# The root of the next chunk behind all evictions, the packed words loaded sooner, one late root for the result of the quantised layer, and turned tokens first in the router stage

**Profiler page.** The page is one execution under the profiler, slowest core; times in us unless marked ns, Lnnn a source line. Parts: engine busy times, 40 slices in busy tenths (PEclk is TensorE's granted clock), DMA queues, the critical chain, the costliest instruction groups (busy, mean ns, idle before and its releaser), DMA issues. The chain is left out here.

```text
span 3334.2 us, 52360 instructions
## 1 busy us (share of the span) xinstructions
PE 2832.8 (85%) x16808; PEld 1304.5 (39%) x16808; DVE 2030.4 (61%) x4130; ACT 1445.3 (43%) x2105; POOL 931.2 (28%) x1108
## 2 busy tenths in 40 slices
PE   5768888859999999299979999999565999898898
PEld 2323333324444444144423333333233446665343
DVE  5668888844554443233346666665585676765885
ACT  3436666642222232134325555555366115664232
POOL 2422212212233333134321111111375002231762
PEclk8879999989999999699979999999787999999899
DMA  4221211221111200322233222321686216987642
GB/s 144 87 56 42 46 45 42 50 73 26 38 51 48 54 14 13 154 77 90 101 95 75 65 65 70 75 65 43 189 285 229 89 35 234 308 292 254 210 133 101
DMA packets 236778, 347.21 MB, mean 104 GB/s; under 512 B 97511, under 2 KB 131943, under 8 KB 228048
## 3 DMA queue, kind: packets, MB, share of 16 engines
q1 hardware_dynamic: 220256, 307.60, 30.0%
q0 software_dynamic: 15360, 30.26, 3.1%
q10 hardware_dynamic: 1008, 7.34, 0.6%
HBM read 242.78 MB, written 122.16 MB: 109 GB/s over the span
## 5 line engine op out<-in xcount | busy, mean ns | idle before, releaser
L792 DVE TENSOR_REDUCE b_mx<-b_pS 128x1 f32<-128x512 f32 (+3 forms) x1536 | 788.4, 553 | 269.0 <-PE b_pS L675 203.7
L757 ACT ACTIVATE b_pt<-b_pA 128x1024 bf16<-128x1024 f32 (+7 forms) x768 | 580.1, 808 | 522.7 <-PE b_pA L697 516.2
L675 PE MATMUL b_pS<-b_ks,b_qs 96*128 96x512 bf16 (+7 forms) x1536 | 487.7, 340 | 110.4 <-DVE b_mx L792 64.8
L654 POOL TENSOR_SCALAR_AFFINE_SELECT b_pt<-b_pt 128x256 bf16<-128x256 bf16 (+1 forms) x512 | 201.9, 406 | 960.3 <-ACT b_pt L757 960.1
L711 PE MATMUL b_pO<-b_pt,b_vt 128*33 128x512 f32 (+7 forms) x2304 | 382.8, 439 | 0.2
L697 PE MATMUL b_pA<-b_qs,b_ks 97*128 97x512 f16 (+7 forms) x1536 | 370.8, 327 | 3.6 <-ACT b_pt L757 3.5
L2204 PE MATMUL m_pG<-m_xT,we 128*128 128x512 f16 x1536 | 344.1, 381 | 7.2 <-DMA m_xT<-xnt 7.2
L1289 PE MATMUL d_pG<-d_xT,Wg 128*128 128x512 bf16 x1408 | 314.7, 382 | 20.4 <-DVE d_xT L1451 19.7
L675 PEld LDWEIGHTS b_pS<-b_ks,b_qs 96*128 96x128 bf16 (+1 forms) x1536 | 148.2, 97 | 457.3 <-DVE b_mx L792 339.6
L1301 PE MATMUL d_pY<-Wd,d_hT 128*128 128x512 f16 x1056 | 232.8, 379 | 5.0 <-POOL d_hT L1382 5.0
L679 PE MATMUL b_pS<-identb,mask_qk 128*128 128x128 bf16 x1024 | 229.7, 225 | 0.0
(11 more groups left out here) (283 smaller groups left out, 3894.8 us busy)
## 6 DMA issues: line engine op xcount, KB each, us to landing
qk<-a_qk SPq DMA_DIRECT2D x24, 1024.0 KB, 4.1
b_qs<-qk SPq DMA_DIRECT2D x128, 128.0 KB, 2.8
b_ks<-qk SPq DMA_DIRECT2D x128, 128.0 KB, 3.0
ot<-b_ot SPq DMA_DIRECT2D x128, 128.0 KB
m_ws<-in_L_ffn_Wg SPq DMA_DIRECT2D x64, 256.0 KB, 4.4
m_ws<-in_L_ffn_Wu SPq DMA_DIRECT2D x64, 256.0 KB, 4.6
m_ws<-in_L_ffn_Wd SPq DMA_DIRECT2D x64, 256.0 KB, 5.5
yb<-m_ye SPq DMA_DIRECT2D x64, 256.0 KB, 4.3
```

The lines of the kernel that those rows point to most:

```text
L654: nc.gpsimd.affine_select(out=diag, in_=diag, compare_op=ALU.is_ge, fill=0.0, base=0, pattern=[[0, 2], [1, P]], channel_multiplier=-1).the ...
L675: last = nc.tensor.matmul(pS[:, slot, 0:w], qs[u][0:KR, a, i * P:(i + 1) * P], ks[u][0:KR, a, half * CH:half * CH + w], start=True, stop=n ...
L757: nc.scalar.activation(pt[:, n % RINGP, :, 0:w], pA[:, n % 2, :, 0:w], ACT.Exp, scale=scale).then_inc(s_exp, 1)
L792: nc.vector.tensor_reduce(mx[:, half, a, i:i + 1], pS[:, (u * USES + idx) % 2, 0:w], AX.X, ALU.max).then_inc(s_mx, 1)
```

**Timings so far.**

| | us |
|---|---|
| median of 3 runs | 3333.86 |
| lowest to highest | 3328.64 to 3334.98 |
| profiled execution, its own time | 3335.92 |
| its span in the trace | 3334.2 |

**Task.**

```python
# x: [4, 1024, 512] bf16
x = x + ln(attn0(ln(x)))            # q, k, v = split(ln(x) @ W_qkv + b_qkv); causal softmax per head; @ W_out + b_out
x = x + ln(ffn0(ln(x)))
x = x + ln(attn1(ln(x)))
x = x + ln(moe(ln(x)))              # logits = flat @ Wr + router_bias; top 4 of 64 experts; two shared ones

def ln(x, eps=1e-5):
    m = mean(x); v = var(x)
    return (x - m) / sqrt(v + eps)

def ffn0(x):                        # weights packed, 4 bits each, with a scale per group of 128
    w_gu = dequant_fp4(gate_up_packed, gate_up_scales)      # [2816, 512]
    w_down = dequant_fp4(down_packed, down_scales)          # [512, 1408]
    gate, up = split(x @ w_gu.T)
    h = silu(gate) * up
    y = h @ w_down.T
    rms = sqrt(mean(y * y) + 1e-6)
    return y / rms
```

**Modification.** In the first projection the second chunk's tokens come with a load and a semaphore of their own, the packed words and scales are loaded ahead of the other tokens, ScalarE's root for the next chunk stands behind all eight evictions of q and k, and the first two parts of unpacking stand behind the first chunk's v. In the quantised layer the two roots of the result (one of rms, one of the layer norm) become one, on `var + EPS * (mean^2 + var + EPS_RMS)`; its moments, its root, its scaling (`put_out`), its sum with the residual (`result`) and its store are made during the next chunk, and the copy of the next chunk's turned tokens stands ahead of the last output. In the router stage ScalarE copies the turned tokens before it converts the next chunk's part, and at the start the heads are loaded and converted before the weights.

```diff
@@ -859,7 +859,7 @@
     NR = NI - NB * KD
     gw, dw = INTER // 4, D // 8
     wgu, wmain, wrest = words
-    X_CUTS = (TPC, NT // 4, NT // 2, NT)
+    X_CUTS = (2 * TPC, NT // 2, NT)
     RAW_IN = 16 * len(raw)
     with ExitStack() as ctx:
         a = Phase(nc, ctx, tag)
@@ -890,6 +890,7 @@
         pQ = a.ps("pQ", [P, 4, CH], F32)
         pV = a.ps("pV", [P, 2, D], F32)
         s_w = a.sem("w_in")
+        s_x1 = a.sem("x1_in")
         s_x = a.sem("x_in")
         s_raw = a.sem("raw_in")
         s_const = a.sem("const")
@@ -940,10 +941,11 @@
                 sp.dma_start(bv_in[:, :], b_qkv[2 * D:3 * D].partition_broadcast(P)).then_inc(s_const, 16)
                 with nc.allow_non_contiguous_dma(reason="the bias as a column per 128 outputs, once"):
                     sp.dma_start(bq_in[:, :], b_qkv[0:2 * D].rearrange("(m p) -> p m", p=P)).then_inc(s_const, 16)
+                sp.dma_start(X[:, TPC:2 * TPC, :], x_rows[:, TPC:2 * TPC, :]).then_inc(s_x1, 16)
+                for dst, src in raw:
+                    sp.dma_start(dst, src).then_inc(s_raw, 16)
                 for lo, hi in zip(X_CUTS, X_CUTS[1:]):
                     sp.dma_start(X[:, lo:hi, :], x_rows[:, lo:hi, :]).then_inc(s_x, 16)
-                for dst, src in raw:
-                    sp.dma_start(dst, src).then_inc(s_raw, 16)
                 for c in range(NCH):
                     u = c % 2
                     sp.wait_ge(s_qdone, (c + 1) * NQ)
@@ -985,6 +987,7 @@
                 def unpacked(part):
                     q = part // 2
                     after(dve, s_wf, part - 1)
+                    after(dve, s_bits, part)
                     flat = sign[:, :, :].rearrange("p r o -> p (r o)")
                     sign_main = flat[:, 0:NB * KD * dw].rearrange("p (b r o) -> p b r o", b=NB, r=KD)
                     sign_rest = flat[:, NB * KD * dw:(NB * KD + NR) * dw].rearrange("p (t o) -> p t o", t=NR)
@@ -1021,15 +1024,17 @@
                 dve.wait_ge(s_bias, 4)
                 for c in range(NCH):
                     if c == 0:
+                        dve.wait_ge(s_x1, 16)
+                    if c == 1:
                         dve.wait_ge(s_x, 16 * (len(X_CUTS) - 1))
                     if c + 1 < NCH:
                         normalise(c + 1)
+                    after(dve, s_out[c % 2], 32 * (c // 2))
+                    for t in range(TPC):
+                        v_out(c, t)
                     if c == 0:
                         dve.wait_ge(s_raw, RAW_IN)
                         unpacked(0)
-                    after(dve, s_out[c % 2], 32 * (c // 2))
-                    for t in range(TPC):
-                        v_out(c, t)
                     if c + 1 < NCH:
                         unpacked(c + 1)
 
@@ -1096,8 +1101,6 @@
                 root(0)
                 turned(0)
                 act.wait_ge(s_bias, 4)
-                act.wait_ge(s_raw, RAW_IN)
-                factors(0)
                 for c in range(NCH):
                     u = c % 2
                     after(act, s_out[u], 32 * (c // 2))
@@ -1105,14 +1108,17 @@
                         act.wait_ge(s_q, c * NQ + m + 1)
                         nc.scalar.activation(qk[:, u, m, :], pQ[:, m % 4, :], ACT.Identity, bias=bq[:, m:m + 1]
                                              ).then_inc(s_qdone, 1)
-                        if c + 1 < NCH and m == 1:
-                            root(c + 1)
-                        if m == 2 and c + 1 < NCH:
+                        if m == 2 and 1 <= c and c + 1 < NCH:
                             factors(c + 1)
                         if m == 3 and c >= 1:
                             high(c - 1)
                     if c + 1 < NCH:
+                        root(c + 1)
                         turned(c + 1)
+                    if c == 0:
+                        act.wait_ge(s_raw, RAW_IN)
+                        factors(0)
+                        factors(1)
                 high(NCH - 1)
 
             @block.tensor
@@ -1241,6 +1247,10 @@
                         sp.dma_start(rb[h * HD:(h + 1) * HD, :, :], src.unsqueeze(0).to_broadcast([HD, KD, CH])
                                      ).then_inc(s_at, 16)
 
+                def tokens_out(c):
+                    sp.wait_ge(s_x2, (c + 1) * TPC)
+                    sp.dma_start(X2[:, c * TPC:(c + 1) * TPC, :], z[:, :, :]).then_inc(s_out, 16)
+
                 heads_in(0)
                 sp.dma_start(W[:, :, :], w_out.rearrange("(k p) n -> p k n", p=P)).then_inc(s_w, 16)
                 sp.dma_start(bo[:, :], b_out.partition_broadcast(P)).then_inc(s_w, 16)
@@ -1251,8 +1261,9 @@
                 for c in range(NCH):
                     if c + 2 < NCH:
                         heads_in(c + 2)
-                    sp.wait_ge(s_x2, (c + 1) * TPC)
-                    sp.dma_start(X2[:, c * TPC:(c + 1) * TPC, :], z[:, :, :]).then_inc(s_out, 16)
+                    if c >= 1:
+                        tokens_out(c - 1)
+                tokens_out(NCH - 1)
                 sp.wait_ge(s_out, 16 * NCH)
 
             @block.tensor
@@ -1337,6 +1348,10 @@
                     act.wait_ge(s_var, c + 1)
                     nc.scalar.activation(sd[:, :], vb[:, :], ACT.Sqrt, bias=eps_col[:, 0:1]).then_inc(s_sd, 1)
 
+                def rootz(c):
+                    act.wait_ge(s_ms, c + 1)
+                    nc.scalar.activation(ms[:, 4, :], ms[:, 3, :], ACT.Sqrt).then_inc(s_rt, 1)
+
                 def gate(c, j):
                     n = c * NI + j
                     act.wait_ge(s_gu, n + 1)
@@ -1360,15 +1375,14 @@
                             high(c, j - 1)
                         if more and j == SHIFT_AT - 1:
                             roota(c + 1)
+                        if c >= 1 and j == SHIFT_AT - 1:
+                            rootz(c - 1)
                         if more and j == SHIFT_AT:
                             shifted(c + 1)
                     high(c, NI - 1)
                     if more:
                         root(c + 1)
-                    for k in range(2):
-                        act.wait_ge(s_ms, 2 * c + k + 1)
-                        nc.scalar.activation(ms[:, (2, 5)[k], :], ms[:, (1, 4)[k], :], ACT.Sqrt,
-                                             bias=eps_col[:, (1, 0)[k]:(2, 1)[k]]).then_inc(s_rt, 1)
+                rootz(NCH - 1)
 
             @block.gpsimd
             def _(pool):
@@ -1382,15 +1396,20 @@
                     nc.gpsimd.tensor_tensor(hT[1][:, j, :], hf[:, j % 2, :], hT[0][:, j, :], ALU.subtract
                                             ).then_inc(s_hl, 1)
 
+                def result(c):
+                    for t in range(TPC):
+                        pool.wait_ge(s_z, c * TPC + t + 1)
+                        nc.gpsimd.tensor_tensor(z[:, t, :], z[:, t, :], xin(c, t), ALU.add).then_inc(s_x2, 1)
+
                 tokens(0)
                 for c in range(NCH):
                     for j in range(NI):
                         low(c, j)
                     if c + 1 < NCH:
                         tokens(c + 1)
-                    for t in range(TPC):
-                        pool.wait_ge(s_z, c * TPC + t + 1)
-                        nc.gpsimd.tensor_tensor(z[:, t, :], z[:, t, :], xin(c, t), ALU.add).then_inc(s_x2, 1)
+                    if c >= 1:
+                        result(c - 1)
+                result(NCH - 1)
 
             @block.vector
             def _(dve):
@@ -1461,25 +1480,25 @@
                 def output(c, t):
                     n = down_use(c, t)
                     dve.wait_ge(s_pY, n + 1)
+                    after(dve, s_z, (c - 1) * TPC + t + 1)
                     nc.vector.tensor_scalar(y[:, t, :], pY[:, n % 2, :], 1.0 / (HS * FS), None, ALU.mult).then_inc(s_y, 1)
                     dve.wait_ge(s_y, n + 1)
                     return steps.did(nc.vector.bn_stats(st2[:, t, :], y[:, t, :]))
 
-                def rms(c, last):
+                def moments(c, last):
                     last = fold_stats(nc, dve, steps, last, st2, tmp2)
                     dve.wait_ge(s_dve, last)
                     do(nc.vector.tensor_tensor(ms[:, 0, :], tmp2[:, 0, :], tmp2[:, 0, :], ALU.mult))
-                    nc.vector.tensor_tensor(ms[:, 1, :], ms[:, 0, :], tmp2[:, 1, :], ALU.add).then_inc(s_ms, 1)
-                    dve.wait_ge(s_rt, 2 * c + 1)
-                    do(nc.vector.reciprocal(ms[:, 3, :], ms[:, 2, :]))
-                    do(nc.vector.tensor_tensor(ms[:, 0, :], ms[:, 3, :], ms[:, 3, :], ALU.mult))
-                    nc.vector.tensor_tensor(ms[:, 4, :], ms[:, 0, :], tmp2[:, 1, :], ALU.mult).then_inc(s_ms, 1)
-                    dve.wait_ge(s_rt, 2 * c + 2)
-                    do(nc.vector.reciprocal(ms[:, 0, :], ms[:, 5, :]))
-                    do(nc.vector.tensor_tensor(ms[:, 1, :], ms[:, 0, :], ms[:, 3, :], ALU.mult))
+                    do(nc.vector.tensor_tensor(ms[:, 1, :], ms[:, 0, :], tmp2[:, 1, :], ALU.add))
```

(35 more changed lines are left out.)

**After the run.** New time over old: 0.9972, so close to no change.

The kernel after took 3319.66 us (median of 20 runs, 3314.81 to 3328.41), the kernel before 3328.36 us (median of 20, 3324.63 to 3334.98). The ratio is 0.9972, with a 95% interval of 0.9965 to 0.9979: faster by 0.28%, or 9.3 us (7.0 to 11.7). The forecast was 3291 us, range 3276 to 3313.

The account below looks back on a forecast made before the run. The prediction took three stages, each ending before the next begins, so each saving reaches the end: first projection 22, quantised layer 17, router stage 4, sum 43 us; 3334 - 43 = 3291 us, range 3276 to 3313.

Parts of the forecast that it names:

- The chunks of the first projection: First projection, later chunks: the 2.4 us between normalised rows and transposes goes, 6 x 2.4 = 14 us.
- The start of the first projection: First projection, first chunk: evictions no longer wait for the packed words, 8 of TensorE's 16.3 us idle go.
- The quantised layer: Quantised layer: copy ahead of the last output, small steps and z in the up loop, one root less; stage -17 us.
- TensorE's wait for the copy of the turned tokens: Quantised layer: 19.7 us in all; with the copy ahead of the last output about 18 us go.
- The single root at the end: Quantised layer, last chunk: one root less ends it 1 us sooner.
- The late scaling of the result (z): Quantised layer, up loop: z beside GpSimd's low halves may cost 1 to 2 us in all.
- The router stage: Router stage: ScalarE's copies go ahead of a 0.63 us conversion in five rounds, about 0.8 us each: -4 us.
- The named way to the other side: Early variance, bare late chain 3 us in 7 chunks, late z about 2 us a chunk: 3345 us; slower 0.03.

**Why the prediction was wrong.**

The direction was right (faster), the size was not: 43 us of gain were forecast for the whole change, 9.3 us were measured. In the first projection 22 us were to go, and it grew by 9.2.

**The main cause.** The change gains 22 to 23 us in the quantised layer and loses 9 to 12 us in the first projection. The loss comes from one instruction, ScalarE's root moved behind all evictions. That lets GpSimd's subtractions for the unpacked weights start while VectorE still computes the variance, and a VectorE operation of 0.15 us then takes 5.47 us. With the late root alone the kernel before became 26 us slower (3358.28 us against 3332.31, ratio 1.0085). With the root put back early the changed kernel took 3303.35 us, a ratio of 0.9899 to the kernel before, where the whole change has 0.9972.

**The chunks of the first projection: wrong.** The prediction took 2.4 us off in each of six chunks, because the normalised rows were ready at 78.1 us and the transposes began at 80.49 us. It kept VectorE's variance where it was; that step failed. Each unpacked weight is kept as a high half, its value rounded to f16, which ScalarE writes, and a low half, the rest, which GpSimd writes after it. ScalarE works through one list. With the root ahead of the high halves of the weights, the root's wait for VectorE's variance also held back those halves, and with them GpSimd's low halves. With the root last they come earlier, and GpSimd's low half of the gate and up weights (Wg, every other chunk) starts 0.06 us ahead of a small VectorE operation with two inputs in SBUF; that operation then takes 5.47 us instead of 0.15. In the other chunks, with the halves of the down weights (Wd), three operations take 1.12, 1.08 and 0.76 us where they had taken 0.15 to 0.17. These add 5.32 us in the one kind of chunk and 2.48 us in the other. From a chunk's first q product to the next chunk's root it had been 11.26 and 9.85 us in two neighbouring chunks, and is now 13.76 and 15.18 us, 3.9 us more on average: the slow operations account for all of it.

From the root to the next chunk's first q product it had been 9.34 and 9.97 us and is 8.02 and 8.30 us. So the late root does gain, 1.5 us a chunk rather than 2.4. The transposes do begin 2.3 us sooner behind the root (1.98 us instead of 4.32, in both chunks), as forecast; the rest is given back behind them. TensorE's idle time now lies in one piece of 8.67 or 10.09 us ahead of the transposes. From there to the next q products the granted clock was 0.73, 0.69 and 0.60 in three chunks, against 0.90, 0.79 and 0.85 before, means of the levels 1.2 and 2.4 GHz, and the same work took 6.0, 6.3 and 7.1 us instead of 5.0, 5.6 and 5.3. The first of the three, after and before (stretch, us, busy us of PE, PEld, DVE, ACT and POOL, granted clock, DMA share, GB/s):

```profile
78.10:84.10 6.00, 5.99 (x32) 3.38 (x33) 1.99 (x3) 1.94 (x2) 0.00 (x0) 0.73 0.00 0
80.50:85.50 5.00, 5.00 (x33) 2.87 (x32) 2.03 (x3) 3.42 (x5) 2.50 (x3) 0.90 0.53 187
```

Sum: 3.9 - 1.5 = 2.4 us more per chunk, the 22.8 us measured against 20.4.

That the low halves are the cause was tested in a kernel that kept the root late and only put ScalarE's high halves behind it: 19.0 us a chunk, the stage 22 us shorter than in the changed kernel, 3296.8 us in all. It also shows what the idea was worth: 1.4 us a chunk less than before, and 1.1 less than with the same loads and unpacking and the root early (20.1), not 2.4.

The Trainium skill, "SBUF — State Buffer", section "Who interferes with whom", states that a VectorE instruction with two SBUF inputs contends with a GpSimd instruction that reads SBUF, and in "SBUF: two separate sides" that the pair of ports they share goes to the one that starts first, for the whole instruction, while the other fully blocks. The trace agrees: the 5.47 us operation has two inputs in SBUF and ends with GpSimd's 5.51 us one, while the four statistics instructions of 128x512, with one input each, took 2.47 us together beside GpSimd's 2.28 us pair, the same as alone. Two inputs are not needed in every case, though: the 1.08 us operation above (0.17 alone) is a tensor-scalar one with a single input in SBUF.

**The start of the first projection: right in size, then eaten.** Of the 16.3 us that TensorE stood idle in the first chunk, behind evictions that waited for the packed words, the prediction counted 8. With the root early and the words sooner, the third chunk's q products began at 56.15 us instead of 64.91, 8.8 us sooner. In the change as made they began at 62.37 us, 2.5 us sooner: the second chunk already lost the rest, through another 5.47 us operation and 12.7 us in which the transposes waited for the normalised rows. Even with the root early the start is not free of it: in all four kernels with the new order of unpacking, an unpacking operation of VectorE took 5.56 or 5.57 us instead of 0.22 beside a GpSimd operation of about the same length, ahead of the statistics that the second chunk's evictions wait for (TensorE idle 14.6 us there with the root early). What that costs was not tested.

**The quantised layer: right, a little small.** 17 us were forecast. The new layer alone made the kernel 22 us faster (3309.76 us against 3331.38, ratio 0.9930), and the stage was 22.6 us shorter in the changed kernel. TensorE's wait for the copy of the turned tokens went from 19.7 to 0.8 us (18.9 against 18 forecast). The single root at the end gave about 0.8 us: from VectorE's read of the last output to the next stage's load it was 15.1 us and is 14.3. The late scaling of the result (z) cost 1.7 us, within the 1 to 2 forecast: the down products' wait for GpSimd's halves rose from 5.0 to 6.7 us. Not in the sum was TensorE's own time, which fell from 578.7 to 574.7 us for the same products at a granted clock of 0.98 instead of 0.97.

**The router stage: not shown.** 4 us were forecast. The trace has 1.7 us less for the stage, within the scatter between kernels with the same code. TensorE's wait for ScalarE's copies fell by 3.3 us (47.2 to 43.9), but its wait for GpSimd's low halves of the heads, without the one at the start, rose by 2.8 us (18.5 to 21.3). ScalarE makes the high halves later now, the low halves come after them and the next product waits for those: what one wait gave, the other took. That is read from the trace, and no run had the router stage alone. The forecast also counted five rounds in which ScalarE has both a copy and a conversion; by the loop's bounds (copies from i = 3, conversions up to i = 6) there are four, 3.2 us at its 0.8 us each, near the 3.3 us by which the wait fell.

**The named way to the other side.** The way by which the kernel would have come out slower, at 3345 us, had the variance ready before the evictions end, with the late root, scaling and transposes bare on TensorE. The chain is bare, but the variance is later and not sooner, and the bare chain is no loss: with the low halves out of the way the stage was the shortest of all, at 172.3 us. It also had the late z hold back the down products by 2 us a chunk; seen were 1.7 us in all. Its prices, 7 x 3 and at most 8 x 2 us, add up to 37 us, less than the 43 us of gains, so 3345 us did not follow from them either.

**What to carry to other kernels.**

A wait can be a lock that nobody wrote: an instruction that waits in one engine's list also fixes when everything behind it starts, and what that starts on other engines. Before a waiting instruction is moved, list what becomes free behind it and look in the timeline at what will then run beside it; here it was a 5.5 us GpSimd operation beside a chain of VectorE operations of 0.15 to 0.17 us in SBUF, most with two inputs there. If the move is wanted, move the work it guarded too: the late root with the high halves behind it gave 3296.8 us (ratio 0.9884 to before) where the change as made, with those halves left among the evictions, gave 3319.7 (0.9972).

**What the runs showed of the hardware.**

- A VectorE operation on 128x4 numbers with two inputs in SBUF took 5.47 us beside a 5.51 us GpSimd operation, and 0.15 us alone. A tensor-scalar operation on 128x128 int32 in SBUF took 5.57 us beside one of 5.58 us, and about 0.22 us alone. The cost followed the length of what was in the way and not the work.
- It repeats exactly: 5.47 us in the first three Wg chunks of each of the three kernels in which the low halves are free early, with GpSimd's operation started 0.05 to 0.07 us ahead each time, and in none of the four where the low halves start behind the variance. A VectorE operation that starts first and holds up GpSimd was not seen here.
- Code that no kernel here changed, the mixture, took 740.6 to 748.1 us in seven traces. A stage that the change touches can be read from a pair of traces, the difference of whole spans can't to better than that.
